# Image rows of a deformable convolution: bf16 parts through DRAM, or fp32 from small copies in two row tiles

### Which function is being tuned?

```python
om = conv2d(x, w_off) + b_off                 # 27 maps: 9 off_y, 9 off_x, 9 mask logits
mask = sigmoid(om[:, 18:])
py = off_y + y + ky;  px = off_x + x + kx     # where each of 9 taps samples
# bilinear sample of x at (py, px), zero outside the image
sampled = (v00*w00 + v01*w01 + v10*w10 + v11*w11) * mask
out = einsum('bckhw,ock->bohw', sampled, w)   # w: (16, 16, 9)
out = relu(batchnorm(out + b)) + x
```

### What does the change do?

The bf16 parts, their split on VectorE, ScalarE and GpSimd, and their way through DRAM are gone. Rows of x for one pair are copied from `xp` straight into `xrow`, even rows on partitions 0 to 15, odd rows on 64 to 79. `slot_round` contracts them in fp32 with `w`, 16 rows deep, four rows of an image pair per round, two rounds a chunk instead of three. The image of the first pair is made by `first`, one chunk behind the offset convolution, from `xp` in place: image 0 lies on partitions 0 to 15 and image 4 on 64 to 79. The largest offset is taken chunk by chunk, and the first vertical weights are made during the offset convolution. `to_samples` now has one pair of banks instead of two. `xs` lies in two regions, so that `img` has a place of its own.

```diff
-        xrow = two[0:SPLITS * C, 0, :].bitcast(BF16).rearrange("p (u r h c) -> p u r h c", u=2, r=RPC, h=2)
+        def xs_of(g):
+            return (xs_soon, xs_late)[g // 2][:, g % 2 * XS:(g % 2 + 1) * XS]
+        xrow = two[:, :, 0:RPC * (W + 2)].rearrange("p u (h r c) -> p u h r c", h=2, c=W + 2)
...
                         a, b = (W + 2) * edges[j], (W + 2) * edges[j + 1] - kx
-                        sp.dma_start(xsf[32 * kx:32 * (kx + 1), g, a:b], xp[32 * g:32 * (g + 1), a + kx:b + kx]).then_inc(xs_in[j], 16)
-            with sp.Fori(0, NCH // 2) as step:
-                i = step * 2
-                for u in range(2):
-                    n = i + u
-                    sp.wait_ge(om_out, done(n, 2))
-                    store_px(sp, n, u, 0)
-                    sp.wait_ge(xlo_ready, done(n))
-                    sp.dma_start(xr_dram[:, :, bass.ds(n * CH, CH)], xsp[:, u]).then_inc(px_stored[u], 16)
-                    sp.wait_ge(px_stored[u], 16 * (B + 1) * (step + 1))
-                    sp.sem_inc(px_done, 1)
+                        sp.dma_start(xs_of(g)[32 * kx:32 * (kx + 1), a:b], xp[32 * g:32 * (g + 1), a + kx:b + kx]).then_inc(xs_in[j], 16)
+            for n in range(NCH):
+                sp.wait_ge(om_out, done(n, 2))
+                store_px(sp, n, n % 2, 0)
...
                                  px_dram[bass.ds(g + h * PAIRS, 1), bass.ds(y, GR)].rearrange("b r k c -> b (r k c)").to_broadcast([W, GR * KK * W])
                                  ).then_inc(px_in[line // GR], 16)
-            def load_rows(count, g, c, u):
-                for slot, part in enumerate((0, 1, 2, 0, 1, 0)):
-                    for h in range(2):
-                        sp.dma_start(xrow[C * slot:C * (slot + 1), u, :, h, :],
-                                     xr_dram[bass.ds(C * g + C * PAIRS * h, C), part, bass.ds(c * CH, CH)].rearrange("p (r c) -> p r c", c=W)).then_inc(xr_in, 16)
-                sp.wait_ge(xr_in, 32 * SPLITS * (count + 1))
-                sp.sem_inc(xr_ready, 1)
+            def load_rows(g, c, u):
+                for h in range(2):
+                    image = xp3[C * g + C * PAIRS * h:C * (g + 1) + C * PAIRS * h, RPC * c + 1:RPC * (c + 1) + 1]
+                    for q in range(2):
+                        sp.dma_start(xrow[W * q:W * q + C, u, h], image[:, q:RPC:2]).then_inc(xr_in[u], 16)
+            sp.wait_ge(om_ready, done(NCH - 1, 2))
+            for u in range(2):
+                sp.wait_ge(px_stored[u], 16 * B * NCH // 2)
+            for line in range(0, PXR, GR):
+                load_px(0, line, line)
+            sp.wait_ge(tr_ready, done(NCH - 1))
+            load_rows(0, NCH - 1, 1)
...
-                for line in range(0, PXR, GR):
-                    load_px(0, line, line)
-                sp.wait_ge(im_ready, done(NCH - 2))
-                load_rows(0, 0, NCH - 1, 1)
                 def chunk(g, c, rows, after):
                     s = g * NCH + c
                     if rows:
-                        sp.wait_ge(slot_ready, 3 * s + 2)
-                        load_rows(s + 1, g + 1, c, c % 2)
+                        sp.wait_ge(slot_ready, 2 * s + 2)
+                        load_rows(g + 1, c, c % 2)
                     if after is not None:
                         for line in range(0, RPC, GR):
                             sp.wait_ge(wt_ready, done(s * SPC + line // GR))
                             load_px(after[0], after[1] * RPC + line, line)
-                with sp.Fori(0, PAIRS - 1) as g:
-                    for c in range(NCH):
-                        chunk(g, c, True, (g, c + 1) if c < NCH - 1 else (g + 1, 0))
-                for c in range(NCH - 1):
-                    chunk(PAIRS - 1, c, False, (PAIRS - 1, c + 1))
+                for s in range(PAIRS * NCH - 1):
...
-            pool.sem_inc(xrest_ready, 2)
-            with pool.Fori(0, NCH // 2) as step:
-                i = step * 2
-                for u in range(2):
-                    n = i + u
-                    pool.wait_ge(xhi_ready, done(n))
-                    pool.wait_ge(xlo_ready, n + 2)
-                    pool.sem_inc(pool_turn, 1)
-                    pool.tensor_tensor(grid(xrest, W), xp3[:, bass.ds(n * RPC + 1, RPC), 1:1 + W], grid(xsp[:, u, 0, :], W), ALU.subtract).then_inc(xrest_ready, 1)
-            pool.wait_ge(om_ready, done(NCH - 1, 2))
+            pool.wait_ge(xl_ready, done(NCH - 1))
             pool.memset(img4[:, :, 0:TOP], 0.0).then_inc(zeros_ready, 1)
             pool.memset(img4[:, :, TOP + H:IR], 0.0).then_inc(zeros_ready, 1)
             pool.sem_inc(ad_ready, 2)
             pool.sem_inc(aw_ready, 2)
...
-            w3, hi, md, lo = w_("w"), wparts[:, 0, :], wparts[:, 1, :], wparts[:, 2, :]
-            v.tensor_copy(hi, w3).then_inc(wsp_step, 1)
-            dve.wait_ge(wsp_step, 1)
-            v.tensor_tensor(wtmp, w3, hi, ALU.subtract).then_inc(wsp_step, 1)
-            dve.wait_ge(wsp_step, 2)
-            v.tensor_copy(md, wtmp).then_inc(wsp_step, 1)
-            dve.wait_ge(wsp_step, 3)
-            v.tensor_tensor(lo, wtmp, md, ALU.subtract).then_inc(wsp_step, 1)
-            dve.wait_ge(wsp_step, 4)
-            v.tensor_scalar(wsp[:, :], hi, selw[:, 0:1], None, ALU.mult).then_inc(wsp_step, 1)
-            for part, src in ((1, md), (2, lo)):
-                dve.wait_ge(wsp_step, 4 + part)
...
-            with dve.Fori(0, NCH // 2) as step:
-                i = step * 2
-                for u in range(2):
-                    n = i + u
-                    dve.wait_ge(om_ready, done(n, 2))
-                    dve.wait_ge(tr_ready, free(n))
-                    dve.wait_ge(px_done, free(n))
-                    for h in range(2):
-                        v.scalar_tensor_tensor(two[:, u, h * CH:(h + 1) * CH], PS[:, 2 * h + u, :],
-                                               bcol[:, :], c_("xg"), ALU.add, ALU.add).then_inc(om_out, 1)
-                    dve.wait_ge(xrest_ready, done(n))
-                    v.tensor_copy(xsp[:, u, 1, :], xrest).then_inc(xmid_ready, 1)
-                    dve.wait_ge(xmid_ready, done(n))
-                    v.tensor_tensor(xsp[:, u, 2, :], xrest, xsp[:, u, 1, :], ALU.subtract).then_inc(xlo_ready, 1)
-            def stage(n, u):
-                dve.wait_ge(im_ready, free(n))
+            def peak(n):
+                dve.wait_ge(py_out, done(n, 2))
+                v.tensor_reduce(small[:, 16 + n:17 + n], py[:, n * RPC * PAIRS * KK:(n + 1) * RPC * PAIRS * KK], AX.X, ALU.max,
+                                apply_absolute_value=True).then_inc(off_part, 1)
+            for n in range(NCH):
+                dve.wait_ge(om_ready, done(n, 2))
+                dve.wait_ge(tr_ready, free(n))
+                if n >= 2:
+                    dve.wait_ge(px_stored[n % 2], 16 * B * (n // 2))
                 for h in range(2):
-                    v.tensor_tensor(
-                        two[:, u, :].rearrange("p (r h c) -> p r h c", h=2, c=W)[:, :, h, :],
-                        xp3[:, bass.ds(RPC * n + 1, RPC), 1:1 + W],
-                        c_("bmask")[:, h * PAIRS:h * PAIRS + 1].unsqueeze(2).to_broadcast([P, RPC, W]),
-                        ALU.mult).then_inc(is_ready, 1)
-            dve.wait_ge(tr_ready, done(NCH - 1))
-            dve.wait_ge(px_done, done(NCH - 2))
-            stage(0, 0)
-            dve.wait_ge(px_done, done(NCH - 1))
-            stage(1, 1)
-            dve.wait_ge(py_out, done(NCH - 1, 2))
-            v.tensor_reduce(small[:, 10:11], py, AX.X, ALU.max, apply_absolute_value=True).then_inc(off_max, 1)
-            stage(2, 0)
-            stage(3, 1)
+                    v.scalar_tensor_tensor(two[:, n % 2, h * CH:(h + 1) * CH], PS[:, 2 * h + n % 2, :],
+                                           bcol[:, :], c_("xg"), ALU.add, ALU.add).then_inc(om_out, 1)
+                if n >= 1:
+                    peak(n - 1)
+            peak(NCH - 1)
+            dve.wait_ge(off_part, NCH)
+            v.reduce_max(small[:, 10:11], small[:, 16:16 + NCH], axis=AX.X).then_inc(off_max, 1)
             dve.wait_ge(off_row, 1)
             v.reduce_max(small[0:1, 11:12], PS[0:1, 3, 0:P], axis=AX.X).then_inc(off_step, 1)
             dve.wait_ge(off_step, 1)
             v.tensor_scalar(flag[:, :], small[0:1, 11:12], float(BR), None, ALU.is_gt).then_inc(flag_ready, 1)
-            with dve.Fori(2, NCH // 2) as step:
-                for u in range(2):
-                    stage(2 * step + u, u)
             def products(n, line, u):
...
-            with act.Fori(0, NCH // 2) as step:
-                i = step * 2
-                for u in range(2):
-                    n = i + u
-                    act.wait_ge(px_done, free(n))
-                    act.sem_inc(act_turn, 1)
-                    a.activation(grid(xsp[:, u, 0, :], W), xp3[:, bass.ds(n * RPC + 1, RPC), 1:1 + W], ACT.Copy).then_inc(xhi_ready, 1)
-                    act.wait_ge(om_out, done(n, 2))
```

(183 more changed lines are left out.)

23 lines of the change are left out of this document (2 added, 21 removed).

### What does the profiler show before the change?

The page is one execution under the profiler, slowest core; times in us unless marked ns, Lnnn a source line. Parts: engine busy times, 40 slices in busy tenths (PEclk is TensorE's granted clock), DMA queues, the critical chain, the costliest instruction groups (busy, mean ns, idle before and its releaser), DMA issues.

```text
span 931.2 us, 31303 instructions
## 1 busy us (share of the span) xinstructions
PE 701.0 (75%) x11722; PEld 511.0 (55%) x11722; DVE 749.6 (80%) x1006; ACT 590.5 (63%) x1099; POOL 606.3 (65%) x391
## 2 busy tenths in 40 slices
PE   4886888887899778757776777785777767777753
PEld 2533555655335566646555656564656555565643
DVE  1447999998433448998989898997899879999985
ACT  1345667765212169777777787785878768777715
POOL 2004878883311207887888797887798779898970
PEclk9777999999899888898999998998899889999997
DMA  4000000000393345785775785855686585555402
GB/s 155 0 1 0 2 0 0 0 0 1 72 216 98 90 111 121 164 169 113 169 158 121 163 170 135 188 116 120 141 181 127 133 177 150 158 142 159 130 4 91
DMA packets 76059, 98.91 MB, mean 106 GB/s; under 512 B 53918, under 2 KB 57118, under 8 KB 75678
## 3 DMA queue, kind: packets, MB, share of 16 engines
q1 hardware_dynamic: 72928, 96.33, 43.9%
q10 hardware_dynamic: 3006, 0.84, 0.5%
HBM read 84.03 MB, written 6.42 MB: 97 GB/s over the span
## 4 chain that ended last, share of the span: by engine, by line
PE 36%; issue 21%; DVE 19%; SPq 10%; DMA 7%; ACT 4%; DVEq 1%; POOL 1%; ACTq 0%; POOLq 0%
PE PS L1166 35%; DVE region L819 6%; SPq L370 4%; DVE region L831 3%; DMA xr_scratch<-region 3%; SPq L362 2%; SPq L346 2%; DVE region L671 2%; DMA two<-xr_scratch 2%; DVE region L627 2%; DMA region<-px_scratch 2%; SPq L327 1%; ACT region L1061 1%; DVE region L631 1%; DVE region L646 1%
## 5 line engine op out<-in xcount | busy, mean ns | idle before, releaser
L1166 PE MATMUL PS<-region 64*64 64x144 f32 (+3 forms) x10112 | 468.0, 305 | 153.7 <-issue 109.1
L1166 PEld LDWEIGHTS PS<-region 64*64 64x64 f32 (+1 forms) x10112 | 362.4, 142 | 249.4 <-issue 220.0
L819 DVE TENSOR_TENSOR region<-PS,region 128x864 f32<-128x864 f32 x384 | 384.1, 1050 | 53.8 <-PE PS L1166 53.7
L528 POOL TENSOR_TENSOR region<-region 128x768 f32<-128x768 f32 x128 | 202.1, 1579 | 66.1 <-DVE region L819 66.1
L532 POOL TENSOR_TENSOR region<-region 128x864 f32<-128x864 f32 x128 | 223.8, 1748 | 27.4 <-DVE region L819 9.8
L1064 ACT ACTIVATE region<-region 128x1152 f32<-128x1152 f32 x128 | 149.2, 1165 | 57.3 <-PE PS L1166 53.8
L1061 ACT ACTIVATE region<-region,cst 128x1152 f32<-128x1152 f32 x128 | 159.3, 1245 | 22.9 <-DMA region<-px_scratch 21.8
L831 DVE TENSOR_REDUCE region<-region 128x32 f32<-128x960 f32 x128 | 146.3, 1143 | 1.5 <-POOL region L532 1.5
L441 POOL TENSOR_TENSOR region<-region,cst 128x1024 f32<-128x1024 f32 x32 | 61.5, 1922 | 52.2 <-ACT region L938 26.9
L1095 ACT ACTIVATE region<-x,cst (+2 forms) x288 | 86.7, 412 | 0.1
L671 DVE SCALAR_TENSOR_TENSOR region<-region,wr (+4 forms) x57 | 74.6, 1309 | 0.1
(11 more groups left out here) (128 smaller groups left out, 704.0 us busy)
## 6 DMA issues: line engine op xcount, KB each, us to landing
region<-px_scratch SPq DMA_DIRECT2D x256, 288.0 KB, 5.3
two<-xr_scratch SPq DMA_DIRECT2D x300, 16.0 KB, 4.2
xr_scratch<-region SPq DMA_DIRECT2D x8, 384.0 KB
out<-region SPq DMA_DIRECT2D x4, 512.0 KB, 3.0
x<-in_x SPq DMA_DIRECT2D x1, 1536.0 KB, 11.4
cst<-in_consts SPq DMA_DIRECT2D x1, 1234.5 KB, 7.9
region<-xp SPq DMA_DIRECT2D x8, 140.2 KB, 3.0
region<-xp SPq DMA_DIRECT2D x8, 140.1 KB, 3.0
```

Source lines behind the costliest of these rows:

```text
L528: pool.tensor_tensor(two_rows[:, :, :, 0:2 * THIRD - KEEP], two_rows[:, :, :, 0:2 * THIRD - KEEP], two_rows[:, :, :, KEEP:2 * THIRD], ALU. ...
L819: v.tensor_tensor(uu[:, 2 * u:2 * u + 2, :, THIRD * t:THIRD * (t + 1)], PS[:, 2 * t:2 * t + 2, 0:THIRD * C].rearrange("p h (a o) -> p h o ...
L1166: return nc.tensor.matmul(o, l, r, start=start, stop=stop)
```

### What were the times without the change?

| | |
|---|---|
| median of 3 runs | 930.49 us |
| profiled execution | 933.15 us |
| its span | 931.2 us |
| TensorE, VectorE, ScalarE, GpSimd busy | 75%, 80%, 63%, 65% |
| DMA packets | 76059, 98.91 MB, 53918 of them under 512 B |
| VectorE's first product of the steps starts | 351.7 us |
| its last one ends | 902.1 us |
| its work for a step that waits for nothing | 3.95 us |
| matmuls of all kinds, x count | 701.0 us, x11722 |
| rows read back, x count | 16.0 KB each, x300 |

### Faster or slower?

Run time went down by 4.1%.

The changed kernel takes 888.78 us (median of 4 runs, 887.55 to 891.13), against 927.82 us for the kernel before (4 runs, 919.3 to 932.37). The ratio is 0.9592, 95% interval 0.9515 to 0.967: 4.1% faster. The profiled executions are 889.35 us and 933.15 us, their spans 887.5 us and 931.2 us, so the traces differ by 43.7 us.

What follows compares the result with a forecast made beforehand. TensorE was to bound the first chunks at 9.2 us each, VectorE the 128 steps at 3.95 us; 339 + 506 + 20 + 29 = 894 us. Predicted 895 us, 8 in 10 between 878 and 915; faster by over 1% 0.90.

Steps and rivals of the forecast that it cites:

- Stalls in the steps: VectorE's 128 sampling steps: 20 us of stalls counted as left, a gain of 24 us.
- 44 us of stalls: VectorE's products in the kernel before: stalls beyond 506 us for 128 steps, almost wholly where rows are reloaded.
- Start of the steps: VectorE's first product: at 339 us instead of 351.7 us, a gain of 12 us.
- 9.2 us a chunk: Offset convolution with first image: 5.35 + 1.7 + 2.2 us a chunk, bound by TensorE, from about 274 us on.
- the last samples at 331 us: End of the first image on TensorE: the last samples come near 331 us.
- 8 us for evictions, flag and first hats: Between last samples and VectorE's first product: evictions, flag and first hats add 8 us.
- the 12 us forecast: Ahead of VectorE's first product: with split, store and masked stage removed, it starts at 339 us, 12 us gained.
- Pairs of the two row tiles overlap: First image on TensorE: if pairs overlap like the offset convolution's, about 0.27 us each, 2.2 us a chunk.
- The way to the other side: Pairs run one after another, first image 30 us, rounds lengthen steps, all stalls kept: 964 us; slower given 0.04.
- The fp32 rounds fit into the steps: Sampling steps: fp32 rounds add about 0.65 us to two steps in four; TensorE's taps leave room in 3.95 us.
- The sum: Whole kernel: first product 339, products 506, stalls 20, tail 29, together 894 us.

### Why was the prediction right, and which of its steps missed?

**The main cause.** The kernel went from 927.82 to 888.78 us, a gain of 39 us. Of the 43.7 us between the two traces 36 us lie in the 128 steps of the sampling, and what made them is the spacing of the position loads (288 KB each, eight for a chunk of four steps). Before, 12 row copies and a wait for them kept SyncE's queue busy, the eight loads went out back to back, in one chunk in 5.4 us, and all DMA engines were full for 8 to 10 us in nearly every chunk. TensorE's own instructions come over the same DMA engines in packets of 16 KB, one for about 250 matmuls and weight loads (57 packets for 14534 of them in 420 us before, 66 for 16630 after). They came late; TensorE stopped ten times for more than 2 us, 38.0 us in all, in the middle of its work, and VectorE ran dry behind it. The stops lowered TensorE's granted clock too: it was 0.93 in the steps before and 0.98 after. With four row copies the loads go out in pairs over 11 us, and the stops shrink to three, 7.2 us in all: VectorE's idle time in the steps falls from 42.1 us to 9.0 us.

Two runs show that the spacing does it. With the changed kernel's copies untouched and only the position loads bunched, it took 944.96 us, with 59.7 us of idle time; with eight useless copies of small packets added a chunk, but everything spread over the steps, it took 887.54 us, as against 926.72 us with the same copies in a row. The number of small packets and bytes is thus not the cause, and the arithmetic of the row contraction, the same in all of these runs, isn't either. That late instruction packets are the link between full DMA engines and TensorE's stops is inferred: in all 41 stops of over 2 us in three kernels (before, bunched, copies in a row) such a packet starts 2.5 to 3.0 us ahead of the restart, behind at least 4 us of DMA share 0.94 or more. No run changed how instructions are supplied, and none spread the loads in the kernel before.

The Trainium skill (Runtime: NRT & Kernel Launch, Instruction fetch mechanics) says that the instruction store is a FIFO refilled in blocks of 16 KiB by a DMA queue of the sequencer; the trace agrees (57 packets of q8 for 0.93 MB in 420 us of the steps before). The page calls the refill's cost mostly hidden; in the 41 stops it was not, and the measurement decides.

**Stalls in the steps: 20 us left was the forecast, 9 us were left.** The forecast counted 44 us of stalls, said that it could not divide them between SyncE's blocking and TensorE's own issue gaps, and kept 20. The direction was right, the term was too cautious. With SyncE's wait for its rows taken away alone, in the kernel before, it took 918.33 us, about 10 us below 928.96 us; ScalarE's waits for positions fell from 21.8 us to 0.5 us, and in a trace of 925.5 us 34.6 us of idle time stayed. So the larger part was the issue gaps, and that they hang on how the loads are bunched was not in the forecast. The two parts are not separate either: that wait was one of the things that bunched the loads.

**Start of the steps: 339 us forecast, 344.3 us measured, and the miss is twice what it looks like.** The forecast had 9.2 us a chunk for TensorE, the last samples at 331 us, then 8 us for evictions, flag and first hats (the horizontal weights). The trace has 9.05 us a chunk and the last samples at 327.9 us, but that they came early is in large part luck: the offset convolution began at 256.4 us instead of 261.8 us, ahead of everything that the forecast reckons with. With only SyncE's wait taken out of the kernel before, and so with the same attention part, it began at 258.5 us, so at least 3.3 of the 5.4 us differ from one execution to the next. Counted from the convolution in the trace of before, the forecast had 69 us to the last samples and 77 us to the first product; measured were 71.5 and 87.9 us, and 89.9 us before the change. So the removed split, store and masked image stage gained 2 us here, not the 12 us forecast. The term that failed is the 8 us behind the last samples: it was 16.4 us. It left out that the first position loads can only go once the last positions have been stored; then eight of them and four row copies take about 0.6 us each to issue, and the rows, last in the queue, 7.2 us to land. With the rows of the first chunk put ahead of the positions the time from the convolution to the first product fell from 87.9 to 83.9 us and the kernel took 886.65 us, 2.1 us less, with ranges that overlap; there the positions' own landing, 4.5 us, stood in the chain.

**Pairs of the two row tiles overlap.** Forecast 0.27 us a pair, measured 0.286 us: 16.0 us for 56 pairs, at a granted clock of 1.00. A single 144-column fp32 matmul, 128 deep, cost 0.25 us at that clock in the masked image stage of the kernel before (the 48 below, two instructions each; the 16 before them ran at a clock of about 0.5 and took 0.52 us each).

```profile
330.50 12.03 PE L1166 MATMUL PS<-wr,two 128*128 128x144 f32 x96
```

Two of these one after the other take 0.50 us, so the pair costs little more than one. The way to the other side, 964 us, needed the pairs one after another, and they were not.

**The fp32 rounds fit into the steps.** Forecast 0.65 us a round, measured 0.78 us (39.0 us for 50 rounds). A step then holds about 2.9 us of taps and 0.8 us of round on TensorE, under VectorE's 3.95 us. In the run with the useless copies spread out the 128 steps took 508.8 us, 3.97 us each, with rounds in 25 of 32 chunks: they cost next to nothing.

**The sum.** Forecast 339 + 506 + 20 + 29 = 894 us; the trace has 344.3 + 514.4 + 28.8 = 887.5 us. The steps are 11.6 us shorter than forecast, the start 5.3 us later, and the total comes out 6.5 us below the forecast. The start alone hides two errors of opposite sign: from the convolution on it took 10.7 us longer than forecast, and 5.4 us of that were made up by a convolution that began early, more than half of it by chance. That the number came so close is in part luck.

### What carries over to other kernels?

Try asking for the large loads of a steady loop at the pace at which they are used, even where a bunch would be in time: here that was worth 56 us, the same kernel bunched against spread. A queue that is kept busy by many small copies can bunch the loads that stand behind them. When the engine with a long unrolled program shows gaps of 2 to 6 us in the middle of a group without any wait, look at the DMA share just before them and at the packets of the instruction queue; in this kernel the remedy lay with the transfers, not with the engine. Before part of a gain is put down to a stage, compare where that stage begins in the two traces. To tell bunching from volume, run both crosses: same transfers bunched, and more transfers spread.

### What did the runs show of the hardware that was not expected?

- TensorE restarts 2.5 to 3.0 us after a packet of the instruction queue (q8) in 41 of 41 stops of over 2 us, in three kernels, and that packet comes late while the DMA engines are full: none was seen in the 12.6 us before one stop's packet, the last 8 us of them full, where the steps otherwise see one every 6 to 7 us (66 in 420 us after the change).
- TensorE's granted clock fell behind its stops. In the bunched kernel it went to 0.50, the lower of its two levels (1.2 GHz), 1.2 us into a stop that lasts from 618.4 to 623.8 us, and was back at 1.00 (2.4 GHz) from 626.4 us; all 23 stretches at 0.50 in the steps of that kernel begin in or right behind a stop of about 2 us or more. Over the steps it is 0.89 in that kernel (19 stops of over 2 us), 0.93 before the change (10), 0.98 after it (3) and 0.99 with the copies spread (none). How much of VectorE's idle time the slower clock adds to the stops themselves was not separated.
- Added volume cost nothing when spread: 55298 packets in 420 us and a DMA share of 0.67 to 0.69 gave 887.54 us, 24002 packets and a share near 0.6 gave 888.78 us; a share of 0.57 in bunches (500 to 632 us) gave 944.96 us.
- Two fp32 matmuls of 16 rows in row tiles at partitions 0 and 64, which write the two partition halves of one PSUM bank, took 0.286 us together, at a granted clock of 1.00.
- What remains open: the changed kernel's steps still hold 9 us of idle time. Its three stops of 2.1 to 2.7 us also have an instruction packet 2.7 to 2.9 us ahead of the restart, but the DMA share in the 4 us before that packet is only 0.57 to 0.64, so full engines do not explain them. With the copies spread three at a time 3.8 us of idle time are left. Nor is it known why the bunched kernel lost more than the kernel before (59.7 against 42.1 us of idle time).
